# Edge counts by one-hot products in place of scatters into DRAM tables

### Which function is being tuned?

```python
xn = _layernorm(x)
x = x + L0_gnn(xn, edges) + L0_mix(xn)      # graph attention, linear attention
x = x + L0_ffn(_layernorm(x))
...                                          # second layer, with an MLP per edge

def L0_gnn(features, edges):                 # edges: (src, dst)
    emb = features @ W + b
    e = exp(leaky_relu((emb @ a_src)[src] + (emb @ a_dst)[dst], 0.1))
    row_sum = segment_sum(e, src, 1250)
    return segment_sum(e[:, None] * emb[dst], src, 1250) / row_sum[:, None]
```

### What was edited?

The setup merges the edge chunks with the borders of the destination tiles: a path of STEPS = 170 + 10 steps, each with one chunk's sources, its destinations relative to one tile, and a bit that tells whether the step moves to the next tile. The bits are packed 20 to a word. A new stage, before the layernorm, builds for each step a one-hot matrix of destinations (125 x 128) and one of sources (125 x 250) on VectorE, and TensorE adds their product to the tile's place in PSUM, which a register holds; a pass covers 250 of the sources, so there are five passes over 180 steps. ScalarE and VectorE copy the counts to SBUF as 16-bit integers after each pass. The tables, the comparisons, the scatters, the clearing and the table loads are gone; the graph attention multiplies by the counts in SBUF.

```diff
-TABLES = 3
-GR = 10
-KR = 4
-CLEARED = 16 * TABLES * (T + 1)
-SCATTERED = [16 * len(range(i, CH, TABLES)) for i in range(TABLES)]
-CUT = 130
+STEPS = CH + T
+BITS = 20
+WORDS = STEPS // BITS
+SL = 250
+NSL = N // SL
+SLOT = 256
+OR = 20
...
                 dve.memset(rowi[:, :, :, :], -1).then_inc(s_pad, 1)
+                dve.memset(endi[:, :], 0).then_inc(s_pad, 1)
                 dve.memset(env.zero[:, :], 0.0).then_inc(s_zero, 1)
                 dve.memset(env.ones[:, :], 1.0).then_inc(s_zero, 1)
                 dve.memset(env.eps[:, :], EPS).then_inc(s_zero, 1)
+                dve.memset(powf[:, :, :], 1.0).then_inc(s_pow, 1)
+                for i in range(1, BITS):
+                    dve.wait_ge(s_pow, i)
+                    dve.memset(powf[:, :, i:i + 1], float(1 << i)).then_inc(s_pow, 1)
+                dve.wait_ge(s_sel, 7)
+                dve.tensor_copy(stepf[:, :], stepi[:, :]).then_inc(s_path, 1)
+                dve.tensor_copy(spot[:, :], spoti[:, :]).then_inc(s_path, 1)
+                dve.tensor_copy(edge[:, :], edgei[:, :]).then_inc(s_path, 1)
+                dve.tensor_copy(env.day[:, :], env.dayi[:, :]).then_inc(s_path, 1)
+                dve.tensor_copy(env.node[:, :], env.nodei[:, :]).then_inc(s_path, 1)
...
+                dve.tensor_copy(endf[:, 0:2], rowf[:, 1, :, P - 1]).then_inc(s_path, 1)
+                dve.tensor_copy(endf[:, 3:4], rowf[:, 1, 0, P - 1:P]).then_inc(s_path, 1)
+                dve.wait_ge(s_path, 8)
+
+                dve.tensor_tensor(past[:, :, :], endf[:, :].unsqueeze(2).to_broadcast([CR, 4, T - 1]),
+                                  edge[:, :].unsqueeze(1).to_broadcast([CR, 4, T - 1]), ALU.is_ge).then_inc(s_path, 1)
+                dve.wait_ge(s_path, 9)
+                dve.tensor_reduce(tile_[:, :], past[:, :, :], AX.X, ALU.add).then_inc(s_path, 1)
+                dve.wait_ge(s_path, 10)
+                dve.tensor_tensor(stop[:, :], tile_[:, :], spot[:, :], ALU.add).then_inc(s_path, 1)
+                dve.tensor_scalar(base[:, :], spot[:, :], float(P), None, ALU.mult).then_inc(s_path, 1)
+                dve.wait_ge(s_path, 12)
+                for h in range(2):
+                    dve.tensor_scalar(upto[:, h, :], stepf[0:CR, :], stop[:, h:h + 1], None, ALU.is_le).then_inc(s_path, 1)
+                    dve.tensor_scalar(passed[:, h, :], stepf[0:CR, :], stop[:, h:h + 1], None, ALU.is_gt).then_inc(s_path, 1)
+                    dve.tensor_scalar(dstr[:, h, :], rowf[:, 1, h, :], base[:, h:h + 1], None, ALU.add).then_inc(s_path, 1)
+                dve.wait_ge(s_path, 18)
+
+                for h in range(2):
+                    dve.scalar_tensor_tensor(chosen[:, h, :], stepf[0:CR, :], stop[:, 2 + h:3 + h], upto[:, h, :],
+                                             ALU.is_gt, ALU.mult).then_inc(s_path, 1)
+                dve.wait_ge(s_sums, 1)
+                dve.tensor_copy(env.srcp[:, :], ps[4][0:P, 0:STEPS]).then_inc(s_path, 1)
+                dve.scalar_tensor_tensor(env.drel[:, :], stepf[:, :], -float(P), ps[5][0:P, 0:STEPS], ALU.mult, ALU.add)\
+                   .then_inc(s_path, 1)
+                dve.tensor_tensor(jrow[:, :], stepf[0:1, :], ps[6][0:1, 0:STEPS], ALU.subtract).then_inc(s_path, 1)
+                dve.memset(move[:, 0:1], 0.0).then_inc(s_path, 1)
+                dve.wait_ge(s_path, 24)
+
+                dve.tensor_tensor(move[:, 1:STEPS], jrow[:, 1:STEPS], jrow[:, 0:STEPS - 1], ALU.subtract).then_inc(s_path, 1)
+                dve.wait_ge(s_path, 25)
+                dve.wait_ge(s_pow, BITS)
+                dve.tensor_tensor(move[:, :], move[:, :], powf[:, :, :].rearrange("o w b -> o (w b)"), ALU.mult).then_inc(s_path, 1)
+                dve.wait_ge(s_path, 26)
+                dve.tensor_reduce(wordf[:, :], move[:, :].rearrange("o (w b) -> o w b", b=BITS), AX.X, ALU.add).then_inc(s_path, 1)
+                dve.wait_ge(s_path, 27)
+                dve.tensor_copy(env.words[:, :], wordf[:, :]).then_inc(s_path, 1)
...
+                pe.wait_ge(s_zero, 3)
+                pe.wait_ge(s_path, 20)
+                for h in range(2):
+                    pe.matmul(ps[4][0:P, 0:STEPS], rowf[:, 0, h, :], chosen[:, h, :], start=(h == 0), stop=(h == 1))
+                for h in range(2):
+                    pe.matmul(ps[5][0:P, 0:STEPS], dstr[:, h, :], chosen[:, h, :], start=(h == 0), stop=(h == 1))
+                for h in range(2):
+                    last = pe.matmul(ps[6][0:2, 0:STEPS], env.ones[0:CR, 0:2], passed[:, h, :], start=(h == 0), stop=(h == 1))
+                last.then_inc(s_sums, 1)
+
+
+def count_edges(env):
+
+    env.stage += 1
+    nc = env.nc
+    f = {n: env.sem("count_" + n) for n in ("hot_dst", "hot_src", "zero", "used", "done", "out_a", "out_d")}
+    with ExitStack() as ctx:
+        sb = lambda n, s, d=F32: env.sb(ctx, n, s, d)
+        hd = sb("hotd", [P, STEPS, 128], F16)
+        hs = sb("hots", [P, OR, SL], F16)
+        nil = sb("nil", [P, 512], F16)
+        big = ctx.enter_context(nc.psum_tensor(f"big_{env.stage}", [128, 16 * SLOT], F32))
+        with nc.Block() as block:
+            def evacuate(eng, p, half):
+                eng.wait_ge(f["done"], p + 1)
+                for j in range(half, T // 2, 2):
+                    to = env.cnt[:, 2 * j:2 * j + 2, sl(p, SL)]
+                    of = big[0:P, 2 * j * SLOT:2 * (j + 1) * SLOT].rearrange("p (j s) -> p j s", s=SLOT)[:, :, 0:SL]
+                    if half:
+                        eng.tensor_copy(to, of).then_inc(f["out_d"], 1)
+                    else:
+                        eng.activation(to, of, ACT.Copy).then_inc(f["out_a"], 1)
+
+            @block.vector
+            def _(dve):
+                dve.memset(nil[:, :], 0.0).then_inc(f["zero"], 1)
+                for p in range(NSL):
+                    for k in range(STEPS):
+                        n = p * STEPS + k
+                        if p == 0:
+                            dve.tensor_scalar(hd[:, k, :], env.day[:, :], env.drel[:, k:k + 1], None, ALU.is_equal)\
+                               .then_inc(f["hot_dst"], 1)
+                        if n >= OR and n % 5 == 0:
+                            dve.wait_ge(f["used"], (n - OR) // 5 + 1)
+                        dve.tensor_scalar(hs[:, n % OR, :], env.node[:, sl(p, SL)], env.srcp[:, k:k + 1], None, ALU.is_equal)\
+                           .then_inc(f["hot_src"], 1)
+                        if p and k == OR - 6:
+                            evacuate(dve, p - 1, 1)
+                evacuate(dve, NSL - 1, 1)
+
+            @block.scalar
+            def _(act):
+                for p in range(NSL):
+                    evacuate(act, p, 0)
+
+            @block.tensor
+            def _(pe):
+                pe.wait_ge(f["zero"], 1)
+                for p in range(NSL):
+                    if p:
+                        pe.wait_ge(f["out_a"], 3 * p)
+                        pe.wait_ge(f["out_d"], 2 * p)
+                    for j in range(T // 2):
+                        pe.matmul(big[:, 2 * j * SLOT:2 * (j + 1) * SLOT], nil[:, 0:128], nil[:, :], start=True, stop=False)
+                    at = 0
+                    for k in range(STEPS):
+                        n = p * STEPS + k
+                        if n % 5 == 0:
+                            pe.wait_ge(f["hot_src"], n + 5)
+                            if p == 0:
+                                pe.wait_ge(f["hot_dst"], k + 5)
+                        if k % BITS == 0:
+                            word = pe.value_load(env.words[0:1, k // BITS:k // BITS + 1], min_val=0, max_val=(1 << BITS) - 1)
+                        at = pe.snap((at + ((word >> (k % BITS)) & 1) * SLOT) & (15 * SLOT))
+                        last = pe.matmul(big[:, bass.ds(at, SL)], hd[:, k, :], hs[:, n % OR, :], start=False, stop=False)
+                        if n % 5 == 4:
+                            last.then_inc(f["used"], 1)
+                    for j in range(T // 2):
+                        last = pe.matmul(big[:, 2 * j * SLOT:2 * (j + 1) * SLOT], nil[:, 0:128], nil[:, :], start=False, stop=True)
+                    last.then_inc(f["done"], 1)
+
+
...
-            def _(sp):
-                for g in range(KR):
-                    load_keys(env, sp, keys, key_rows, g)
-                clear_counts(env, sp, cnt)
...
-def scatter_counts(env, g, cnt, first, last):
-
-    c_fin = env.sem("count_ready")
-    c_put = [env.sem(f"count_scattered{i}") for i in range(TABLES)]
-
-    for c in range(first, last):
-        if c % GR == 0:
-            g.wait_ge(c_fin, c // GR + 1)
-        if c >= TABLES:
-            g.wait_ge(c_put[c % TABLES], 16 * (c // TABLES))
-        g.indirect_dma_start(out=cnt[c % TABLES][:, :],
-                             out_offset=bass.IndirectOffsetOnAxis(ap=env.cidx[:, c:c + 1], axis=0),
-                             in_=env.cnum[:, c:c + 1], in_offset=None, compute_op=ALU.add)\
-         .then_inc(c_put[c % TABLES], 16)
-
-
...
```

(211 more changed lines are left out.)

18 lines of the change are left out of this document (removed).

### What did one profiled run look like?

The page is one execution under the profiler, slowest core; times in us unless marked ns, Lnnn a source line. Parts: engine busy times, 40 slices in busy tenths (PEclk is TensorE's granted clock), DMA queues, the critical chain, the costliest instruction groups (busy, mean ns, idle before and its releaser), DMA issues. The chain is left out here.

```text
span 3258.0 us, 40872 instructions
## 1 busy us (share of the span) xinstructions
PE 2541.5 (78%) x10976; PEld 1589.2 (49%) x10976; DVE 1904.9 (58%) x4640; ACT 1386.8 (43%) x3809; POOL 1223.2 (38%) x880
## 2 busy tenths in 40 slices
PE   1185700424999988999999936999999998987988
PEld 1044300111675435666666624666666665643453
DVE  2137700212334246888888876999999995233373
ACT  1011000001011026888888825888888884000320
POOL 0006788821000005666666603555656552000000
PEclk9997755767788988999999967999999999987997
DMA  4333311223110305555555514444444442001001
GB/s 150 117 117 69 62 1 1 9 103 128 39 61 1 102 19 141 155 156 155 156 156 155 151 32 109 106 97 94 91 93 94 93 93 75 1 6 58 0 1 32
DMA packets 339575, 266.91 MB, mean 82 GB/s; under 512 B 233316, under 2 KB 276155, under 8 KB 339419
## 3 DMA queue, kind: packets, MB, share of 16 engines
q0 software_dynamic: 223040, 136.22, 18.4%
q1 hardware_dynamic: 116459, 129.77, 13.6%
HBM read 229.52 MB, written 77.13 MB: 94 GB/s over the span
## 5 line engine op out<-in xcount | busy, mean ns | idle before, releaser
L1534 PE MATMUL pey<-W2Ev,erT 128*125 128x512 f16 x2040 | 470.2, 380 | 0.0
L1534 PE MATMUL pey<-W2Ek,erT 128*125 128x512 f16 x2040 | 468.0, 379 | 0.0
L377 POOL DMA_INDIRECT counts<-cnum,cidx x170 | 337.4, 1985 | 322.3 <-DMA counts<-shared 227.3
L1313 POOL DMA_INDIRECT hg<-hidden_k,srci x170 | 210.8, 1240 | 476.6 <-issue 473.4
L1534 PEld LDWEIGHTS pey<-W2Ev,erT 128*125 128x125 f16 x2040 | 273.3, 137 | 137.0 <-issue 1.6
L1534 PEld LDWEIGHTS pey<-W2Ek,erT 128*125 128x125 f16 x2040 | 272.5, 136 | 136.4
L1313 POOL DMA_INDIRECT hg<-hidden_v,srci x170 | 207.7, 1222 | 344.8 <-DVE ehs L1342 249.1
L1342 DVE TENSOR_TENSOR ehs<-peh,hg 125x512 f32<-125x512 f32 x340 | 235.0, 691 | 137.2 <-PE peh L1516 125.9
L1456 ACT ACTIVATE esq<-ehs 125x512 f32<-125x512 f32 x340 | 214.4, 630 | 137.3 <-DVE ehs L1342 137.2
L1320 POOL DMA_INDIRECT eqg<-queries,dsti x170 | 206.0, 1212 | 175.0 <-DVE logits L1385 173.7
L1326 POOL DMA_INDIRECT aggregate<-etot,scati x170 | 231.9, 1364 | 69.0 <-issue 49.3
(11 more groups left out here) (356 smaller groups left out, 4534.8 us busy)
## 6 DMA issues: line engine op xcount, KB each, us to landing
ef<-in_edge_attr SPq DMA_DIRECT2D x340, 62.5 KB
counts<-shared SPq DMA_DIRECT2D x30, 610.4 KB
shared<-counts SPq DMA_DIRECT2D x30, 610.4 KB
shared<-edge_keys SPq DMA_DIRECT2D x17, 610.4 KB
edr<-in_dst SPq DMA_DIRECT2D x170, 61.0 KB
mixW_w<-in_L_mix_w_qkv SPq DMA_DIRECT2D x1, 3072.0 KB
mixW_w<-in_L_mix_W_qkv SPq DMA_DIRECT2D x1, 3072.0 KB
aggregate<-shared SPq DMA_DIRECT2D x11, 257.8 KB
```

The source lines that it names most:

```text
L377: g.indirect_dma_start(out=cnt[c % TABLES][:, :], out_offset=bass.IndirectOffsetOnAxis(ap=env.cidx[:, c:c + 1], axis=0), in_=env.cnum[:, c ...
L1313: g.indirect_dma_start(out=hg[:, u, :], out_offset=None, in_=tab[mode][:, :], in_offset=bass.IndirectOffsetOnAxis(ap=env.srci[:, c:c + 1], ...
L1534: last = pe.matmul(py[u % 2][0:P, :], rT[:, u, r, sl(k)], W2[:, w2, k, :], start=(k == 0 and r == w2), stop=(k == KC - 1 and r == 1))
```

### How long did it take before?

| | before |
|---|---|
| median of three runs | 3257.26 us |
| span of the profiled execution | 3258.0 us (one of the same kernel, 0.02% over that median) |
| TensorE (PE) busy | 2541.5 us, 78% |
| VectorE (DVE) busy | 1904.9 us, 58% |
| ScalarE (ACT) busy | 1386.8 us, 43% |
| GpSimd (POOL) busy | 1223.2 us, 38% |
| HBM read, written | 229.52 MB, 77.13 MB |

### What was predicted before the run?

Until its edge pass the kernel was taken to be bound by the count tables in DRAM, not by an engine. 3257 - 450 removed + 330 for the new stage = 3137 us; predicted 3130 us, range 3010 to 3280.

### Faster or slower?

Run time went up by 1.9%.

The change makes the kernel slower: 3314.7 us (median of four, 3310.81 to 3315.89) against 3254.7 us in the same comparison, a ratio of 1.0191 (95% interval 1.0173 to 1.0208), 60 us more. The profiled execution has a span of 3309.0 us against 3258.0, 51 us more; the one after is the shortest of its four runs.

A forecast was written before the change was run, and what follows sets the result against it.

The forecast's parts named there:

- the kernel was held by the tables' clearing, the scatters and the table loads: Before the edge pass: TensorE's waits of 102.54, 176.37 and 82.44 us hang on scatters and tables, all on the path.
- this was worth 450 us: Setup, layernorm, attention and graph stage: removing the tables and scatters saves 7, 100, 212 and 132 us, about 450 us.
- Attention without the comparisons between its products: Attention stage: it takes some 205 us without comparisons and with no wait for scatters, together 212 us less.
- VectorE writes a one-hot in 0.2 to 0.28 us: New count stage: VectorE's one-hots take 0.2 to 0.28 us a step, 190 to 280 us in all.
- the product of 250 columns is cheap: New count stage, TensorE: a product of 250 columns takes no more than 190 ns.
- a step of register instructions takes 0.3 us: New count stage: a guess of 0.3 us a step, 270 us of the stage's 330 us.
- the stage was put at 330 us: New serial count stage in front of everything: 270 + 45 + 15 us for steps, words and five evacuations.
- The word from SBUF: New count stage: each new word of bits costs a guessed 1 us, 45 us in all.
- A change of pass: New count stage: copying the counts out of PSUM after each pass, 15 us for five evacuations.
- The other side: Count stage: register instructions and dynamic addresses make a step 0.5 us, stage 510 us, kernel near 3320 us; slower 0.17.

### Why was the prediction wrong?

The forecast was 3130 us and faster; it became 3314.7 us and slower by 1.9%. The main cause: working out each product's address in registers of TensorE's sequencer costs five instructions at about 0.1 us, one after the other, and so 0.53 us a step (0.55 in the mean), 900 times. With them the new count stage takes 547 us, which is more than the 495 us that fell away elsewhere, 490 of them in the three stages that the scatters and their tables had held. With the address worked out once per 20 steps and all products kept (which leaves out the moves between tiles within those 20), the stage took 218.5 us and the kernel 2986.66 us, 8.3% under the kernel before; with four more register instructions per step the kernel took 3670.28 us.

Point by point:

- That the kernel was held by the tables' clearing, the scatters and the table loads, and that all of it lay on the path: right. TensorE's waits before the attention, before the graph attention and before the weighted products, 102.54, 176.37 and 82.44 us, fell to 0.93, 1.12 and 21.91 us.
- That this was worth 450 us: right in kind, 45 us too low. Layernorm, attention and graph attention lost 101.6, 233.6 and 154.6 us, where 100, 212 and 132 had been written, and the setup 5.5 us for 7. Attention without the comparisons between its products took 183.7 us rather than 205, and TensorE needed 46.15 us for the hundred weighted products that the table loads had stretched to 137.
- That VectorE writes a one-hot in 0.2 to 0.28 us: right at the low end. Where nothing held it, 32 took 6.34 us, 0.2 us each. The total written beside it, 190 to 280 us, does not follow: the 900 and 180 one-hots at that one price are 216 to 302 us. With VectorE setting the pace the stage took 218.5 us.
- That the product of 250 columns is cheap, at most 190 ns: right at a granted clock of 1.00, where 20 back to back took 2.58 us, 0.13 us each; at 0.50 ten took 2.26 us, 0.23 us each. Cheap it was at both: with half the columns in every product the kernel took 3315.08 us, no less.
- That a step of register instructions takes 0.3 us, 270 us in all: this is the step that failed. It was a guess, without a row behind it, and the whole balance hung on it: the stage was put at 330 us and needed to stay under what was removed. No run shows 0.3 us a step. Five instructions took 503 of a step's 531 ns, and the 855 steps without a word took 471 us. The word from SBUF, put at 1 us, which no run shows either, adds some 0.6 us: the step with one in it is 1.12 us long (306.79 to 307.91 us in the timeline) where the others are 0.53. A change of pass, put at 3 us, takes 5.7 us, the word and the step behind it included.
- The other side had been named with its mechanism: 0.5 us a step, 510 us, 3320 us in all, and was given 0.17. The mechanism came true. That the number did too, almost, is in part luck: the stage took 37 us more than 510, and what was removed was worth 45 us more than 450. The range, which ended at 3280 us, cut it off. A term that the forecast had priced from no row, on a serial path, with 900 repeats, should have widened the range to hold both values, and moved the chances towards even.

The price could have been read beforehand: the view of a line lists the register instructions, for the kernel before as well. TensorE's sequencer runs this row of it in the edge pass:

```profile
L1547 PEldq FUSED_REGOPS  x312: 46/46/46, 2036.4 to 2707.1; - x156
```

Two of these records follow each other with nothing of TensorE's between them 66 times. Their starts lie 123 to 155 ns apart, 124 in the median, though each is 46 ns long. An estimate from that distance is 0.6 us for five instructions, twice the guess.

The wait views alone would mislead. They charge 32.4 us of the products' idle time to VectorE's one-hots, though VectorE itself stood idle for 292.0 us waiting for TensorE; of these 46 waits, 40 stand at a step that reads a new word, and it is the word that makes them long (0.76 us in the mean, where 0.17 is usual). The busy time of a product, 385 ns, looks like the cost of a step, but with 125 columns less it fell to 285 and nothing came of it. The list of what the sequencer ran, at the product's own line, holds the cause, and there the median record lengths of 36 and 42 ns are less than half of the distance between the records.

Whether register instructions that do not depend on one another would follow more closely was not tried in the changed kernel.

### What carries over to other kernels?

A register instruction on TensorE's sequencer, at 0.1 us in these runs, is not free beside 0.2 us of work: count those that come with every dynamic address, price them, and compare the sum per step with what the engines need. If an address must be worked out at run time, do it once for many products: that took the stage here from 547 to 218.5 us, though in a kernel that leaves out part of the moves. To give the work to the data (a wider one-hot, a fixed place) instead of the sequencer is another way, which no run here tried. And when an unpriced term is multiplied by 900 on a serial path, find its price before the sum is trusted.

### What was not expected of the hardware?

In a step of the changed kernel, register instructions with records of 32 to 68 ns stand 92 to 126 ns apart, and 3600 more of them took 99.7 ns each. They overlap with a running product (the next one starts 21 ns after the product was started) but not with one another.

The pace of the count stage did not follow the granted clock: it stayed at 1.73 to 1.77 of PE's instructions per us when the clock fell from 1.00 to 0.51. The changed kernel in three stretches of the count stage (busy time and instructions of PE, PEld, DVE, ACT and POOL, granted clock, DMA share, GB/s):

```profile
150.00:250.00 100.00, 67.00 (x173) 18.24 (x174) 37.40 (x172) 1.54 (x3) 0.00 (x0) 1.00 0.00 1
250.00:400.00 150.00, 100.74 (x266) 27.84 (x264) 54.51 (x252) 1.54 (x3) 0.00 (x0) 0.53 0.00 1
400.00:550.00 150.00, 100.43 (x262) 27.24 (x262) 54.54 (x252) 1.55 (x3) 0.00 (x0) 0.51 0.00 1
```

The second and third stretch with half of the columns in each product:

```profile
250.00:400.00 150.00, 76.66 (x267) 27.86 (x265) 54.54 (x252) 1.54 (x3) 0.00 (x0) 1.00 0.00 1
400.00:550.00 150.00, 75.61 (x262) 27.48 (x262) 54.67 (x253) 1.55 (x3) 0.00 (x0) 1.00 0.00 1
```

In the changed kernel's first stretch the granted clock is 1.00, in the others 0.53 and 0.51, with one short product per half microsecond in all three; PE's instructions per us are 1.73, 1.77 and 1.75. With half of the columns the clock stayed at 1.00, and they are 1.78 and 1.75.

A value read from SBUF into a register adds about 0.6 us to its step: 1.12 us for a step with one where 0.53 is usual. The load's own record is 304 ns long in the median, and the sequencer's next one starts 362 ns after the load's start. That one and one more belong to the load, and the address's own begin 662 ns after the load's start.
